# Moving the row and bias additions of three dense edge stages from GpSimd to DVE

## The edit

In `gat_out` and `gcn_out` the addition of the loaded rows (`x2` or `h`) to the loaded sums becomes the first instruction of DVE's step `pre`. In `gat_in` the addition of the bias to `x2` becomes a DVE step of lag 3, behind `pre` in the slot. GpSimd keeps the fetches and the scatters.

```diff
                 @block.gpsimd
-                    def add_rows(k, u):
-                        wait_in(pool, "agg", k, u)
-                        wait_in(pool, helped, k, u)
-                        nc.gpsimd.tensor_tensor(agg[:, u, :, :], agg[:, u, :, :], tile[helped][:, u, :, :], ALU.add).then_inc(helped_done, 1)
-                    def add_bias(k, u):
-                        pool.wait_ge(turned, U * k + u + 1)
-                        nc.gpsimd.tensor_tensor(tile["x2"][:, u % 2, :, :], tile["x2"][:, u % 2, :, :],
-                                                gat_all[:, None, :].broadcast_to([P, GN, D]), ALU.add).then_inc(biased, 1)
...
                     if tail:
-                        straight(SG, [(add_rows, 0), (scatter_out, product_lag + 4)], U)
+                        straight(SG, [(scatter_out, product_lag + 4)], U)
...
-                    elif helped:
-                        in_slots(pool, SG, [(add_rows, 0)], U)
                     elif kind == "gat_in":
-                        straight(SG, [(lambda k, u: find_step(pool, U * k + u), 0), (add_bias, 0)], U)
+                        straight(SG, [(lambda k, u: find_step(pool, U * k + u), 0)], U)
...
                 @block.vector
                     def pre(k, u):
                         g, s = U * k + u, u % 2
+                        wait_in(dve, "agg", k, u)
                         if helped:
-
+                            wait_in(dve, helped, k, u)
+                            nc.vector.tensor_tensor(agg[:, u, :, :], agg[:, u, :, :], tile[helped][:, u, :, :], ALU.add).then_inc(helped_done, 1)
                             dve.wait_ge(helped_done, g + 1)
-                        else:
-                            wait_in(dve, "agg", k, u)
...
+                    def add_bias(k, u):
+                        dve.wait_ge(turned, U * k + u + 1)
+                        nc.vector.tensor_tensor(tile["x2"][:, u % 2, :, :], tile["x2"][:, u % 2, :, :],
+                                                gat_all[:, None, :].broadcast_to([P, GN, D]), ALU.add).then_inc(biased, 1)
...
                     steps += [(pre, 0)]
                     if tail:
                         steps += [(factors(out_norm), product_lag + 1)]
+                    if kind == "gat_in":
+                        steps += [(add_bias, turn_lag + 1)]
                     if gat:
                         steps += [(take_scores, product_lag + 1)]
```

## The computation

```
x2 = LN(sums + x1);            h2a = x2_normed @ W1      # gat_in;  the stored x2 also gets the bias b2
x3 = LN(sums + coef*h + x2);   h3a = LN(x3) @ W6 + c6    # gat_out; coef*h is the self loop
x4 = relu((sums + h)*dis + b) + x3                       # gcn_mid, no line of it is changed
x5 = relu((sums + h)*dis + b7) + x4
out = LN(x3 + x5 @ Wp + bp)                              # gcn_out, scattered to the node's row
```

## Where the time went without the edit

| what | value |
|---|---|
| time, median of 3 runs | 8034.78 us (8033.51 to 8051.97) |
| profiled execution: its time, its span | 8046.19 us, 8044.4 us |
| busy over the span: PE, DVE, ACT, POOL | 72%, 63%, 51%, 48% |
| `gat_in`, 3790 to 4200 us: DVE, ACT, POOL busy; DMA share | 223.6, 215.7, 339.9 us; 0.71 |
| `gat_out`, 6199 to 6630 us: DVE, ACT, POOL busy; DMA share | 360.4, 343.1, 117.0 us; 0.82 |
| `gcn_out`, 7620 to 8044 us: DVE, ACT, POOL busy; DMA share | 362.2, 161.5, 311.8 us; 0.79 |
| first to last start of the 49 POOL adds: `gat_in`, `gat_out`, `gcn_out` | 3799.7 to 4187.9, 6205.4 to 6575.1, 7626.2 to 7985.8 us |
| an add of 128x1024: POOL L2062 and L2066; DVE L2233 and L2236 | 2.37 to 2.39 us; 1.21 and 1.23 us |
| DVE L1465 (128x4): minimum anywhere; median in `gat_in` | 161 ns; 1327 ns |

### Its profile

How to read it: one execution, slowest core, us unless ns; L and a number is a source line. 1 busy time by engine, 2 the same in 40 slices (tenths; PEclk the granted TensorE clock), 3 DMA queues, 4 the chain that set the end, 5 groups by cost and what they waited for, 6 DMA issues and landing times. The chain is left out here.

```text
span 8044.4 us, 104388 instructions
## 1 busy us (share of the span) xinstructions
PE 5777.1 (72%) x26988; PEld 4303.3 (53%) x26988; DVE 5052.0 (63%) x13127; ACT 4097.6 (51%) x8982; POOL 3830.5 (48%) x3414
## 2 busy tenths in 40 slices
PE   0794069889999799577669968899685880483087
PEld 0784047666766577455556645777454550252054
DVE  6100357877777511487547788657787973574398
ACT  0353347777777522144556635556443883354233
POOL 0757767666666276212877501036311227203677
PEclk9997579999999888688889978999887895687588
DMA  4674666666666455375768756787566875796586
GB/s 53 194 241 155 208 182 225 220 220 220 215 222 227 146 193 193 125 237 196 258 234 261 231 178 222 277 277 257 170 232 218 318 261 195 259 328 210 204 315 243
DMA packets 751452, 1774.26 MB, mean 221 GB/s; under 512 B 159564, under 2 KB 345170, under 8 KB 750766
## 3 DMA queue, kind: packets, MB, share of 16 engines
q1 hardware_dynamic: 574366, 1505.15, 53.3%
q0 software_dynamic: 126016, 255.86, 11.9%
q10 hardware_dynamic: 50768, 9.83, 1.0%
HBM read 894.27 MB, written 884.01 MB: 221 GB/s over the span
## 5 line engine op out<-in xcount | busy, mean ns | idle before, releaser
L1885 POOL TENSOR_TENSOR nodes_x<-nodes_x,bp_all 128x512 f32<-128x512 f32 x196 | 248.8, 1271 | 1368.6 <-DVE nodes_x L1985 1207.1
L1560 POOL DMA_INDIRECT first_got<-sums,first_xw_in x392 | 402.8, 1028 | 437.5 <-PE first_ps_t L1586 325.5
L1123 DVE SCALAR_TENSOR_TENSOR sum_run<-sum_run,not_first_d,sum_rows 128x256 f32<-128x256 f32 x588 | 286.1, 487 | 336.3 <-ACT sum_rows L1093 318.2
L1632 PE MATMUL first_ps_h<-wa,first_at 128*128 128x264 f32 x1568 | 391.2, 405 | 102.1 <-DVE first_x_in L1745 85.0
L1621 PE MATMUL first_ps_h<-w,first_zt 128*128 128x256 f32 x1568 | 453.8, 413 | 0.0
L1893 PE MATMUL gat_f_node_h<-w,nodes_t 128*128 128x256 f32 x1536 | 442.0, 411 | 0.0
L1038 POOL DMA_INDIRECT sum_rows<-h3b,loc x196 | 191.1, 975 | 489.6 <-POOLq L177 430.2
L1632 PEld LDWEIGHTS first_ps_h<-wa,first_at 128*128 128x128 f32 x1568 | 303.7, 199 | 169.3 <-issue 66.1
L1146 PE MATMUL sum_carry<-sum_run,carry_mat_d 128*128 128x256 f32 x6 | 3.0, 603 | 535.3 <-DVEq L1126 535.3
L1893 PE MATMUL gat_s_node_h<-w,nodes_t 128*128 128x256 f32 x1080 | 371.8, 476 | 0.0
L1644 PE MATMUL first_ps_h<-wb,first_bt 128*128 128x264 f32 x1568 | 367.0, 388 | 6.3 <-ACT first_h2a_out L1705 5.0
(11 more groups left out here) (476 smaller groups left out, 18208.8 us busy)
## 6 DMA issues: line engine op xcount, KB each, us to landing
sums<-sum_run SPq DMA_DIRECT2D x112, 896.0 KB, 4.2
x<-first_x_out SPq DMA_DIRECT2D x196, 512.0 KB, 6.6
first_xw_in<-xw SPq DMA_DIRECT2D x98, 528.0 KB, 4.7
h2a<-first_h2a_out SPq DMA_DIRECT2D x98, 528.0 KB, 7.5
h2b<-first_h2b_out SPq DMA_DIRECT2D x98, 528.0 KB, 5.6
project_x<-in_x SPq DMA_DIRECT2D x98, 512.0 KB
xw<-project_rows SPq DMA_DIRECT2D x98, 512.0 KB, 3.2
first_x_in<-in_x SPq DMA_DIRECT2D x98, 512.0 KB, 5.8
```

Source lines behind the costliest of these rows:

```text
L1123: st.then(nc.vector.scalar_tensor_tensor(run[:, s, j, :], prev, t["not_first"][:, g * GE + j:g * GE + j + 1], rows[:, u, j, 0:D], ALU.mult ...
L1560: nc.gpsimd.indirect_dma_start(out=got[:, b, j, :], out_offset=None, in_=sums[:, :], in_offset=bass.IndirectOffsetOnAxis(ap=xw_in[:, b, j, ...
L1632: last = nc.tensor.matmul(ps_h[:, j, 0:RW], at[:, s, c, j * P:(j + 1) * P], wa[:, c, :], start=c == 0, stop=c == 1)
L1885: nc.gpsimd.tensor_tensor(x, x, bp_all[:, None, :].broadcast_to([P, self.M, D]), ALU.add).then_inc(self.x3_biased, 1)
```

## On the chip

Run time went up by 2.0%.

| | before | after |
|---|---|---|
| time, median | 8034.15 us (8018.8 to 8051.97, 4 runs) | 8189.19 us (8187.72 to 8198.15, 4 runs) |
| ratio after to before, 95% interval | | 1.0197 [1.0179, 1.0214] |
| span of the profiled execution | 8044.4 us | 8186.6 us |
| busy over the span: DVE, ACT (ScalarE), POOL (GpSimd) | 63%, 51%, 48% | 62%, 50%, 43% |

The account below looks back on a forecast made before the run. The prediction took a one-group loop through ScalarE, DVE and the x2 store to bound gat_in, and DVE to be nearly saturated in gat_out and gcn_out. +153, +18 and +12 us made +183 us: 8218 us, range 8140 to 8275.

Parts of the forecast that it names:

- GpSimd as the limit of `gat_in` before: gat_in: GpSimd has hardly a gap in a group's 8.09 us; taking its add off would free about 2.3 us a group.
- a loop that does not close: gat_in, opposite case: ScalarE and DVE slip, about 6.5 us a group; kernel 7987 us; chance of faster 0.07.
- The loop and its length: gat_in: normalising, root, DVE's steps, bias add, store, next normalising take 11.2 us a group against 8.09; +153 us.
- the one from the end of a normalising to the root: gat_in, part of the loop's sum: the root starts 1.28 us after a normalising ends.
- What closes the loop: gat_in: the next normalising waits for the store of x2, 2.67 us from the store's issue to that normalising.
- The two saturated stages: gat_out and gcn_out: DVE, busy nearly all the time, gains 60 us of adds each, regains waits; +18 and +12 us.
- waits between dependent instructions: gat_out and gcn_out: one more such wait on DVE, about 0.08 us a group.

## Looking back

### Why the prediction was right, and where it was off

Main cause, shown: the bias add of `gat_in`. On GpSimd it ran apart from the rest. On DVE it stands behind the factors of the group two further on and the sum and statistics of the group three further on. The factors wait for ScalarE's root, and that stands behind the newest normalising; the next normalising waits for the store that this add releases. The loop has the length of one group, and `gat_in` went from 7.83 to 10.92 us a group, 148 us of the 155 by which the kernel is slower. With the add moved to the front of DVE's slot and nothing else changed, the kernel took 7961.5 us instead of 8189.2. With the add back on GpSimd and the two other adds left on DVE, it took 8038.7 us.

- GpSimd as the limit of `gat_in` before: right. With the add on DVE, either first in its slot or with four buffers for both stored tiles, a group takes 6.4 or 6.2 us in the mean instead of 7.8, at a DMA share of 0.93 or 0.94. Once the buffers are full, the latter takes 6.43 us, near the 6.5 that the prediction gave for a loop that does not close.
- The loop and its length: the loop is right, and its total is close because two errors nearly cancel. It was added up to 11.2 us, 3.1 more than the 8.09 us of a group before, for each of 49 groups: +153 us. Once the buffers are full, a group takes 8.13 us before and 11.43 us after, 3.31 more, but for 44 groups only; with the first four intervals that makes +148 us. So the loop was sized some 0.2 us too short and counted for too many groups. That the means over the stage (7.83 and 10.92 us) also differ by 3.09 us is chance. The part that was too short is the one from the end of a normalising to the root: 1.28 us in the forecast, 1.61 us in the group shown after (4002.93 to 4004.54 us), where taking the product, which stands between them, waits 0.18 us for the store of its tile `h_out`.
- What closes the loop: named too narrowly. The prediction had only the store of x2. With four buffers for x2 alone the kernel still took 8159.4 us, because the store of `h_out`, the product's tile, stands behind the store of x2 in SyncE's order: ScalarE's wait of 309.8 us for the one became a wait of 293.6 us for the other. With the add left where the change put it and four buffers for both tiles, it fell to 7946.4 us. The prediction's time did not depend on this, since the second loop is about as long as the first; a remedy built on it would have brought 30 of 243 us.
- The two saturated stages: over-sized, and their sign rests on the stage times alone. `gat_out` was given +18 us and `gcn_out` +12 us: 14 and 8 us of net work on DVE, and 4 us in each for waits between dependent instructions. From DVE's first to its last sum they measured +9 and +4. With these two additions alone on DVE the kernel took 8038.7 us, a ratio of 1.0008 [0.9998, 1.0018] to the kernel before, which bounds them to about 14 us, not the 30 of the sum. Between these two sums DVE's busy time grew by 10.5 us (351.5 to 362.0) and 3.1 us (344.8 to 347.9), and its idle time changed by -1.6 and +0.9 us. So the 4 us of waits in each stage did not come: the instruction behind the new add waited 7.2 and 7.0 us for it, but other waits shrank by as much or nearly so.
- The time: 8218 us was forecast, 8189.2 measured. Of the 29 us between them, 17 are the two saturated stages and 5 `gat_in`; the rest, 7 us, is less than runs of one kernel differ.

Why DVE's busy time grew so little: in `gat_in` before, DVE's L1465, of 128x4 elements, started at 3987.62 us while GpSimd's add was running (3986.51 to 3988.87) and ended at 3988.89. The Trainium skill, page "SBUF — State Buffer", section "SBUF: two separate sides", says that the port pair the two engines share is an exclusive lock held for the whole instruction, also against a DVE operation with two SBUF inputs beside a GpSimd operation that reads SBUF. The trace agrees: the median of this line in `gat_in` fell from 1327 to 161 ns when GpSimd's add was gone.

The Trainium skill, page "Perfetto Trace Analysis", section "Optimization Strategy", says that a gap repeating on the engine that should be saturated can mean too few buffers. ScalarE's wait before a normalising, 6.6 us in the mean (309.8 us in 47 times), was such a gap. With four buffers for x2 it closed and a gap as long opened ahead of another step; with four for both stored tiles no such gap was left.

### What to carry to other kernels

When a step moves to another engine, its place in that engine's in-order list can matter more than its duration: write down what the steps ahead of it wait for, follow what it releases (a store, a buffer), and if the path comes back within one group, its length is the new time of a group. A step that releases a buffer belongs ahead of the steps that wait for the newest group; if it must stand behind them, every tile whose store is issued behind it needs more buffers, not just its own. Take a group's time in the middle of the stage, from start to start, and multiply it by the groups that run at that pace: here the first four intervals only filled buffers, and the mean from the first to the last start was 7.83 us where a group took 8.13.

### What was not expected of the hardware

GpSimd's scatters in `gcn_out` got slower once its adds there were gone: their median went from 974 to 1132 ns and their sum from 195.4 to 230.5 us, while DVE worked through 49 more adds. It cost nothing, as GpSimd stood idle 149.3 us waiting for ScalarE ahead of them. With only the two row additions on DVE the median was 1134 ns too, so it comes with the change in `gcn_out` itself. What delays them is not shown.

The granted TensorE clock went with the pace of the stage: in the window from 3850 to 4050 us it was 0.87 of full speed before, 0.80 with the change, and 0.98 with four buffers for both tiles, where PE was busy 148.8 of 200 us instead of 115.5. Of the two levels, 1.2 and 2.4 GHz, the stage that waited most for its own loop got the most of the lower one. It did not set that pace, as no matmul lies on the chain that closes the loop.
